# Spreading the destination scores of a graph stage with eight wide vector operations, asking its edge list in groups of four columns, and a node table laid out by partitions

**Profile.** One profiled execution on the slowest core, in us unless ns is written; L12 is line 12 of the kernel. 1 busy time (PEld: TensorE's weight loads), 2 busy tenths in 40 slices (PEclk: granted clock), 3 DMA queues, 4 the chain that ended last, 5 costly groups with the idle time before them and its releaser, 6 DMA issues.

```text
span 921.8 us, 10710 instructions
## 1 busy us (share of the span) xinstructions
PE 421.3 (46%) x3533; PEld 325.9 (35%) x3533; DVE 602.0 (65%) x2231; ACT 232.9 (25%) x490; POOL 208.5 (23%) x214
## 2 busy tenths in 40 slices
PE   5993765467455789777786430000001148400000
PEld 5873765446442155456663220000001136400000
DVE  4999999467798999877989786222231001552487
ACT  2689585055121312231012310000000024000121
POOL 0000000000000000010000377777777300017405
PEclk9997779685596789987798565555555568555555
DMA  9100000100000000010000101111112500011002
GB/s 185 32 1 2 1 2 1 20 9 1 3 1 1 0 2 2 1 30 1 1 1 1 21 10 11 10 10 10 10 10 44 6 0 1 1 70 10 6 0 46
DMA packets 30779, 13.19 MB, mean 14 GB/s; under 512 B 25321, under 2 KB 30057, under 8 KB 30449
## 3 DMA queue, kind: packets, MB, share of 16 engines
q0 software_dynamic: 6144, 2.37, 4.3%
q1 hardware_dynamic: 21664, 9.04, 4.1%
q10 hardware_dynamic: 2904, 0.98, 0.8%
HBM read 8.48 MB, written 3.90 MB: 13 GB/s over the span
## 4 chain that ended last, share of the span: by engine, by line
DVE 21%; another core or an unknown queue 16%; PE 10%; issue 4%; POOL 2%; DMA 1%; ACT 1%; DVEq 0%; ACTq 0%; POOLq 0%
DVE bank L2238 4%; PE bank L2068 3%; DVE state_x L1765 2%; PE bank L2055 2%; PE bank L1536 2%; POOL node_rows L2035 2%; DVE xb L1972 1%; DVE xa L1970 1%; PE bank L1556 1%; DVE segment_rows L2278 1%; DVE state_x L1762 1%; PE bank L1596 1%; PE bank L1608 1%; PE bank L1586 1%
## 5 line engine op out<-in xcount | busy, mean ns | idle before, releaser
L2024 POOL DMA_INDIRECT gathered<-node_table,list_src_i x160 | 156.7, 979 | 155.9 <-issue 155.9
L2068 PE MATMUL bank<-e_w,masked_scores 128*128 128x64 f32 x256 | 37.5, 319 | 174.2 <-DVE state_x L2392 173.4
L2068 PEld LDWEIGHTS bank<-e_w,masked_scores 128*128 128x128 f32 x256 | 36.7, 233 | 178.0 <-DVE state_x L2392 173.6
L431 ACT ACTIVATE dst_one_hot<-dst_lo,sign_edges 128x256 bf16<-128x256 bf16 x224 | 90.8, 511 | 16.7 <-PE bank L488 16.7
L488 PE MATMUL bank<-dst_one_hot 128*128 128x128 bf16 x1024 | 72.0, 244 | 39.6 <-DVE dst_one_hot L558 39.6
L2238 DVE SCALAR_TENSOR_TENSOR bank<-list_node_one_hot,node_rows_own,bank 128x192 f32<-128x192 bf16 x124 | 43.3, 418 | 67.7 <-remote 65.9
L488 PEld LDWEIGHTS bank<-dst_one_hot 128*128 128x128 bf16 x1024 | 70.7, 112 | 41.0 <-DVE dst_one_hot L558 40.6
L558 DVE TENSOR_SCALAR dst_one_hot<-dst_hi 128x256 bf16<-128x256 bf16 x512 | 76.1, 344 | 0.3 <-ACT edge_keys_then_tokens L415 0.3
L2392 DVE TENSOR_TENSOR state_x<-bank,e_b 128x512 f32<-128x512 f32 x16 | 11.0, 691 | 84.9 <-remote 45.4
L2035 POOL DMA_INDIRECT node_rows<-segment_table,segment_end_i x32 | 30.7, 959 | 109.1 <-DMA segment_table<-segment_rows 99.7
L2093 ACT ACTIVATE edge_weight_and_decay<-edge_weight_and_decay 128x512 f32<-128x512 f32 x3 | 1.9, 629 | 174.7 <-DVEq L2271 174.7
(11 more groups left out here) (445 smaller groups left out, 1003.3 us busy)
## 6 DMA issues: line engine op xcount, KB each, us to landing
gathered<-node_table,list_src_i POOLq DMA_INDIRECT x160
segment_table<-segment_rows SPq DMA_DIRECT2D x3, 768.0 KB
dst_one_hot<-in_L_ffn_edge_index SPq DMA_DIRECT2D x2, 1024.0 KB, 7.4
out_dram<-edge_keys_then_tokens SPq DMA_DIRECT2D x4, 256.0 KB, 2.6
images_then_col_weights<-in_x SPq DMA_DIRECT2D x2, 441.0 KB
images_then_col_weights<-in_x ACTq DMA_DIRECT2D x2, 441.0 KB
e_w<-in_L_ffn_W SPq DMA_DIRECT2D x6, 128.0 KB, 4.3
node_rows<-segment_table,segment_end_i POOLq DMA_INDIRECT x32
```

Of the source, the lines that this page charges most:

```text
L431: ins = act.activation(hot[q % 2][:, :, 64 + HOTS + k, :], x, ACT.Sign, bias=edge[:, k:k + 1])
L2024: pool.indirect_dma_start(Gt[:, j, :], None, A["table"], bass.IndirectOffsetOnAxis(ap=G.src_i[:, j:j + 1], axis=0)).then_inc(gat[g // per_ ...
L2068: ins = pe.matmul(G.bank[6 + n % 2][:, (u * EXP1 + e) * D:(u * EXP1 + e + 1) * D], HH[:, u, e, h * P:(h + 1) * P], W2[:, e, :], start=True ...
```

**Starting point.**

| | us |
|---|---|
| median of three runs | 925.54 (923.52 to 925.65) |
| profiled execution, its own time | 923.78 |
| its span, first to last instruction | 921.8 |
| VectorE / TensorE / ScalarE / GpSimd busy | 602.0 / 421.3 / 232.9 / 208.5 |
| gathers of list columns: count, first start, last start | 160, 520.31, 724.49 |
| VectorE on destination scores, first start to last end | 543.79 to 661.44 |
| chunk 0 starts, chunk 1 starts, chunk 2 starts | 664.07, 795.69, 808.45 |

**Task.**

```
h = (x @ W_gat).reshape(M, HEADS, NUM_EXPERTS)          # M = 4096 nodes, 4 heads, 4 experts
a_src, a_dst = (h * att_src).sum(-1), (h * att_dst).sum(-1)
e = leaky_relu(a_src[src] + a_dst[dst]); e_max = segment_max(e, dst)
ee = exp(e - e_max[dst]); denom = segment_sum(ee, dst)
agg = segment_sum(h[src] * (ee / denom[dst]), dst)
scores = layernorm(agg).mean over heads; top 2 of 4 experts, softmax weights g
out = sum_e g_e * (gelu(x @ W1[e] + b1[e]) @ W2[e] + b2[e])
```

**Modification.** Three edits.

- **Destination scores.** The 32 x 4 scores of a partition are copied into a PSUM bank once. For each head, one multiplication of the whole one-hot (32 x 192) by the head's scores, read from PSUM and repeated along the columns, writes 6144 f32 elements to SBUF, into the tile `state_x` that later takes the experts' output; one reduction then sums over the 32 nodes, reading at a stride of 192 elements. 128 + 2 operations with 33 waits become 9 operations with 9 waits.
- **Groups of four.** `ASK` = 4 in place of 16: the columns asked are rounded up to a multiple of 4. GpSimd has 48 groups, each in an `If`, in place of 12.
- **The table.** Row p*32 + c in place of c*128 + p: each partition writes 3072 bytes in one piece. `read_list` computes that row from the source node with two more operations. Row 4095 is the same node in both.

```diff
+ASK_BITS = 2
+ASK = 1 << ASK_BITS
 # sizes
-  f.then(dve.tensor_scalar(tmax[:, :], tmax[:, :], 15.0, None, ALU.add))
+  f.then(dve.tensor_scalar(tmax[:, :], tmax[:, :], ASK - 1.0, None, ALU.add))
-  f.then(dve.tensor_scalar(G.groups[:, :], p_i[:, :], 4, None, ALU.logical_shift_right))
+  f.then(dve.tensor_scalar(G.groups[:, :], p_i[:, :], ASK_BITS, None, ALU.logical_shift_right))
-  f.then(dve.tensor_scalar(asked[:, :], asked[:, :], 256.0, 16.0, ALU.mult, ALU.max))
+  f.then(dve.tensor_scalar(asked[:, :], asked[:, :], 16.0 * ASK, 16.0, ALU.mult, ALU.max))
 # sizes, for chunk j of the three
-  f.mark(dve.tensor_scalar(asked[:, j:j + 1], r_g[:, :], float(-(CW // 16) * j), float(CW // 16), ALU.add, ALU.min))
+  f.mark(dve.tensor_scalar(asked[:, j:j + 1], r_g[:, :], float(-(CW // ASK) * j), float(CW // ASK), ALU.add, ALU.min))
 # read_list
-  o.then(dve.tensor_scalar(G.src_i[:, :], G.key_i[:, :], NTOK - 1, None, ALU.bitwise_and))
+  o.mark(dve.tensor_scalar(G.src_i[:, :], G.key_i[:, :], P - 1, 5, ALU.bitwise_and, ALU.logical_shift_left))
+  o.then(dve.tensor_scalar(G.key_i[:, :], G.key_i[:, :], NTOK - 1, 7, ALU.bitwise_and, ALU.logical_shift_right))
+  o.then(dve.tensor_tensor(G.src_i[:, :], G.src_i[:, :], G.key_i[:, :], ALU.bitwise_or))
 # table
-  sp.dma_start(A["table"].rearrange("(c p) f -> p c f", p=P), G.tab[:, :, :]).then_inc(G.table_out, 16)
+  sp.dma_start(A["table"].rearrange("(p c) f -> p c f", p=P), G.tab[:, :, :]).then_inc(G.table_out, 16)
 # graph
-  own_score = [G.bank[4 + i][:, 0:2 * PART].rearrange("p (h n) -> p h n", h=2) for i in range(2)]
+  own_score = G.bank[4][:, 0:NC * HEADS].rearrange("p (c h) -> p c h", h=HEADS)
+  by_node = G.xo.rearrange("p c f -> p (c f)")[:, 0:NC * PART].rearrange("p (c n) -> p c n", n=PART)
-  fold = PART // 16
-  per_chunk = CW // 16
+  fold = PART // ASK
+  per_chunk = CW // ASK
 # graph, GpSimd: the gathers of group g
-  for j in range(16 * g, 16 * g + 16):
+  for j in range(ASK * g, ASK * g + ASK):
 # nodes_of_list
-  for c in range(NC):
-      for h in range(HEADS):
-          to, score = own_score[h // 2][:, h % 2, :], G.tab[:, c, 20 + h:21 + h]
-          if c == 0:
-              f.mark(dve.tensor_scalar(to, at_node[:, c, :], score, None, ALU.mult))
-          else:
-              f.mark(dve.scalar_tensor_tensor(out=to, in0=at_node[:, c, :], scalar=score, in1=to,
-                                              op0=ALU.mult, op1=ALU.add))
-      f.wait()
-  for i in range(2):
-      f.mark(dve.tensor_copy(AD[:, 2 * i:2 * i + 2, :], own_score[i]))
-  f.wait()
+  f.then(dve.tensor_copy(own_score, G.tab[:, :, 20:24]))
+  for h in range(HEADS):
+      f.then(dve.tensor_tensor(by_node, at_node[:, :, :],
+                               own_score[:, :, h:h + 1].to_broadcast([P, NC, PART]), ALU.mult))
+      f.then(dve.tensor_reduce(AD[:, h, :], by_node.rearrange("p c n -> p n c"), AX_X, ALU.add))
```

More of the change, by code:

```diff
@@ L1224, in sizes @@
                     f.mark(dve.tensor_scalar(over[:, 1:2], tmx[:, :], float(SENT_RANKS), None, ALU.is_gt))
-                    f.then(dve.tensor_scalar(tmax[:, :], tmax[:, :], 15.0, None, ALU.add))
+                    f.then(dve.tensor_scalar(tmax[:, :], tmax[:, :], ASK - 1.0, None, ALU.add))
                     f.then(dve.tensor_copy(p_i[:, :], tmax[:, :]))
-                    f.then(dve.tensor_scalar(G.groups[:, :], p_i[:, :], 4, None, ALU.logical_shift_right))
+                    f.then(dve.tensor_scalar(G.groups[:, :], p_i[:, :], ASK_BITS, None, ALU.logical_shift_right))
                     f.then(dve.tensor_copy(r_g[:, :], G.groups[:, :]))
                     for j in range(NCH):
-                        f.mark(dve.tensor_scalar(asked[:, j:j + 1], r_g[:, :], float(-(CW // 16) * j), float(CW // 16),
+                        f.mark(dve.tensor_scalar(asked[:, j:j + 1], r_g[:, :], float(-(CW // ASK) * j), float(CW // ASK),
                                                  ALU.add, ALU.min))
                     f.wait()
-                    f.then(dve.tensor_scalar(asked[:, :], asked[:, :], 256.0, 16.0, ALU.mult, ALU.max))
+                    f.then(dve.tensor_scalar(asked[:, :], asked[:, :], 16.0 * ASK, 16.0, ALU.mult, ALU.max))
                     f.then(dve.tensor_copy(G.asked[:, :], asked[:, :]))
@@ L2028, in _ @@
                     with pool.If(m + k * fold < g + 1):
-                        pool.indirect_dma_start(Gt[:, 16 * g, :], None, A["table"],
-                                                bass.IndirectOffsetOnAxis(ap=G.src_i[:, 16 * g:16 * g + 1], axis=0)
+                        pool.indirect_dma_start(Gt[:, ASK * g, :], None, A["table"],
+                                                bass.IndirectOffsetOnAxis(ap=G.src_i[:, ASK * g:ASK * g + 1], axis=0)
                                                 ).then_inc(gat[g // per_chunk], 16)
@@ L2230, in nodes_of_list @@
         f.then(dve.tensor_copy(end_i[:, :], endf[:, :]))
-        for c in range(NC):
-            for h in range(HEADS):
-                to, score = own_score[h // 2][:, h % 2, :], G.tab[:, c, 20 + h:21 + h]
-                if c == 0:
-                    f.mark(dve.tensor_scalar(to, at_node[:, c, :], score, None, ALU.mult))
-                else:
-                    f.mark(dve.scalar_tensor_tensor(out=to, in0=at_node[:, c, :], scalar=score, in1=to,
-                                                    op0=ALU.mult, op1=ALU.add))
-            f.wait()
-        for i in range(2):
-            f.mark(dve.tensor_copy(AD[:, 2 * i:2 * i + 2, :], own_score[i]))
-        f.wait()
+        f.then(dve.tensor_copy(own_score, G.tab[:, :, 20:24]))
+        for h in range(HEADS):
+            f.then(dve.tensor_tensor(by_node, at_node[:, :, :], own_score[:, :, h:h + 1].to_broadcast([P, NC, PART]),
+                                     ALU.mult))
+            f.then(dve.tensor_reduce(AD[:, h, :], by_node.rearrange("p c n -> p n c"), AX_X, ALU.add))
     def rows_of_chunk(dve, f, k, j, count):
```

**Outcome.** Change in run time: -1.3%.

| | before | after |
|---|---|---|
| median of the runs beside each other, us | 925.6 (923.52 to 926.87) | 913.17 (912.38 to 913.8) |
| profiled execution: its own time / span, us | 923.78 / 921.8 | 913.8 / 911.9 |
| VectorE on destination scores | 543.79 to 661.44 | 544.48 to 612.91 |
| chunk 0 starts / TensorE restarts layer 2 | 664.07 / 711.54 | 613.09 / 642.27 |
| ScalarE starts expert group 1 | 747.32 | 706.00 |

The ratio is 0.9872, its 95% interval 0.986 to 0.9885: the kernel is faster by 12.4 us, where 911 was forecast. Chunk 0 started 51.0 us earlier and chunk 1 only 10.2 us. So 41 us were lost in between, as the prediction said most of them would be, but not in the way it said.

What follows compares the result with a forecast made beforehand. Bound: late completions beside GpSimd's gathers, along scores, chunk 0, additions, TensorE, ScalarE, experts, chunks, tail. Chunk 1 at 741.8 + 48.4 − 7 = 783 against 795.7, the rest unchanged, turns 923.78 into 911 us; range 876 to 925.

Steps and rivals of the forecast that it cites:

- Scores: VectorE's destination scores: four products of 6.5 us and four reductions of 10.6, 77 us with waits, chunk 0 at 621.
- The 8 us of waits in the hold: VectorE's scores: some six of the nine waits were to cost 1.4 us each, 8 us together.
- the hold: Stretch beside GpSimd's gathers where an instruction's completion is seen some 1.4 us late for each instruction in line.
- Chunk 0 to TensorE's restart: From chunk 0's start to TensorE's restart in layer 2: as slow as before, 47.5 us, restart at 668.5.
- TensorE: Layer 2 after its restart: 32 matmuls seen 35.8 us later, some 1.1 us each; ScalarE starts group 1 at 704.
- part of that lies after the last gather: Remark on the 35.8 us for layer 2's 32 matmuls before the change: part passed after GpSimd's last gather.
- The hold's end: End of the late completions in the experts: 741.8 with 156 gathers and the earlier start, against 747.3 with 160.
- seven microseconds of experts done inside: Experts' matmuls passing between 704 and 741.8 at 1.1 us each, worth 7 us off the 48.4 to chunk 1.
- Groups and table: GpSimd's gathers and the table write: four gathers less, 5.0 us; table, gathers 0.5 us and VectorE 1 us earlier.
- the hold ends with the gathers: Rival on the late completions: over at 725, chunk 1 at 769, 897 us; chance 0.18 for 890 to 903.
- TensorE is hardly held: Rival on the experts: full speed from 704, chunk 1 at 752, 880 us, or 838; chance 0.15 for 836 to 890.
- GpSimd was not shut out: Denies the rival that wide operations stop GpSimd's gathers: 967 us, or 932 if products alone do; chance 0.10, over 922.

Runs made afterwards that it cites:

- the scores alone: The changed kernel with only the scores' edit, with the old groups of 16 (160 gathers) and the old table: 918.6 us, ratio 0.9938.
- a quarter of the rows: The changed kernel with each of its 156 list gathers bringing rows to 32 of the 128 partitions only: 912.72 us, ratio 0.9859.
- the two kernels that run the one-hot behind the gathers: The changed kernel with all sixteen additions before the one-hot and scores, 999.85 us; or eight before and eight behind chunk 2, 986.97 us.
- both places: The changed kernel with a GpSimd clear of 240 elements behind each list gather (one per about 1.43 us) and each node gather: 865.57 us, ratio 0.935.
- one per 2.14 us: The changed kernel gathering only the even list columns (78 of 156), GpSimd clearing a tile for each odd one: 813.9 us, ratio 0.8805.
- the test at 1.47: The changed kernel, order untouched, with a GpSimd clear of 288 elements a partition behind each list gather only: 877.29 us, ratio 0.9477.
- the chunks early: The changed kernel with chunks 1 and 2 ahead of most expert additions on VectorE, ScalarE's order matched: 886.31 us, ratio 0.9595.

**Why the prediction came out right, step by step.**

- **Scores.** The products took 6.55 us (6.5 forecast) and the reductions 10.41 (10.6), 1.69 ns an element. The strided rows of before had been the right ones to read. By the Trainium skill (SBUF — State Buffer, section "Door 1: The DMA port swizzle") reads off a 16-byte line are dearer; the trace agrees as far as 1.69 against 1.12 ns for the contiguous one (2.286 us for 2048) goes, and no run here tells the line from the stride. The 8 us of waits in the hold were not there, and that is why chunk 0 was early (613 for 621). The likely reason is that only nine instructions wait there, eight of them far longer than 1.4 us.
- **Chunk 0 to TensorE's restart.** Forecast 47.5 us, as before; measured 29.2. Most of its instructions, up to 623 us, ran freely. It looks as if the hold first lets a number of instructions pass: the small score operations had used that allowance up by 566 us, the wide ones had not.
- **TensorE.** Forecast 35.8 us for the 32 matmuls to be seen, at 1.1 us each; measured 63.7 (642.27 to 706.00). This is the step that was read wrongly. The 35.8 us of before were 19.6 for the first block and 16.2 for the second. The first block after a long rest is cheap: it took 19.6 us in after too. The second takes 44.1 us when the hold lasts, as in after, with the scores alone and with a quarter of the rows; before's was cut short by the hold's end. The rate of 1.1 us a matmul was an average of the two, and the held pace is 44.1 / 16 = 2.76. The prediction even named the sign of it ("part of that lies after the last gather") and did not draw the conclusion.
- **These errors cancel.** 8 us early, 18 us early and 28 us late leave ScalarE's start of group 1 at 706.00, for 704 forecast. A right number in the sum is no evidence for the steps before it.
- **The hold's end.** 741.8 forecast, 742.57 seen, and seven microseconds of experts done inside became 5.5 (from its end to chunk 1 it was 48.4 us before, 42.9 after; 42.9 with the scores alone as well). Here too two small errors cancel: the first gather came 1.7 us later instead of 0.5 earlier, and the hold was 6.5 us shorter than before's instead of 5.0 (4 x 1.41 = 5.6 by the formula above). This is the term that carried the forecast: chunk 1 at 785.48 for 783, then 113.7 us to the end of the span for 113.3.
- **Groups and table.** The four gathers were worth about 6 us alone for 5 forecast; the Ifs showed no cost (each gather kept 0.30 us of idle before it). The table gave 2.7 us for 0.5 to 1.
- **The rivals.** That the hold ends with the gathers, and that TensorE is hardly held, are both excluded by the 44.1 us blocks and by the end 21 us behind the last gather. GpSimd was not shut out: the Trainium skill (SBUF — State Buffer, section "Who interferes with whom") says that a reduction on this chip never contends with GpSimd, and a vector instruction with one SBUF input outside the two-port modes doesn't either. The gathers beside both kept 0.95 us. The one-hot with two SBUF inputs again met a gather of 3.17 us, and the scans of chunk 0 one of 2.65; in the two kernels that run the one-hot behind the gathers, no gather but the first took over 1.3 us.

**What to carry to other kernels.**

When waits have no releaser in the profile and an engine issues small DMAs back to back beside them, count the instructions in the held stretch and multiply: that sum, and not the busy time, says what work may stand there. Few wide operations passed this stretch for nothing; a block of 16 matmuls with their weight loads cost twelve times its work. And look at the rate before moving work about: 0.3 us of idle work behind each gather was worth more (48 us with both places) than the change and every reordering tried.

**What the runs showed of the hardware that was not expected.**

- While GpSimd issued indirect DMAs of 128 rows at one per 1.25 us, completions were seen at one per about 1.40 us on VectorE and one per 1.38 us on TensorE, if weight loads count; at one per 2.14 us there was no delay, at 1.47 hardly any, at 1.43 a weak one.
- The backlog reading (1.41 us a DMA) fits eleven stretches within 1.5 us and stood the test at 1.47, but not quite the one at 1.43. What gets through them at that rate is not in the profile. Every time and profile here comes from an execution whose instructions were being recorded; whether the recording has a part in the hold was not tested. It isn't the data: 32 instead of 128 rows left the pace as it was, and chunk 2 started 4 us after the last gather had been issued (726.38 for 722.19 with the chunks early), in the middle of the hold. Why some instructions pass before the hold is felt stays open (the waits in the first 10 us of chunk 0 were as short as without a hold, and chunk 1 ran freely for 12 us after VectorE's rest of 47 us in the kernel with the chunks early).
- The Trainium skill (SBUF — State Buffer, section "Who interferes with whom") says that a DMA never contends with a compute engine. For the data's path no run here contradicts it; for the time until an engine's work is seen as done the measurement decides, 44.1 us against 3.4 for one block of TensorE, with the reservation above.
- The same 384 KB table took 2.3 us to write in pieces of 3072 bytes and 5.1 us in pieces of 96.
